# Tokens with four places and a reordered queue, experts that turn theirs on TensorE, the wide weights' split in the second stage, and band attention's token steps in another order

**Profile.** The page is one execution under the profiler, slowest core; times in us unless marked ns, Lnnn a source line. Parts: engine busy times, 40 slices in busy tenths (PEclk is TensorE's granted clock), DMA queues, the critical chain, the costliest instruction groups (busy, mean ns, idle before and its releaser), DMA issues. The chain is left out here.

```text
span 3907.1 us, 77141 instructions
## 1 busy us (share of the span) xinstructions
PE 3115.2 (80%) x30736; PEld 1828.7 (47%) x30736; DVE 2732.7 (70%) x4021; ACT 2313.1 (59%) x4341; POOL 1073.2 (27%) x1851
## 2 busy tenths in 40 slices
PE   6999999778988732888848888988799879988733
PEld 3646464455665431444424454555445544555411
DVE  4748484666777655343438897788878887898678
ACT  3737375575676421322228887688767786788534
POOL 2232321143223133345522222222222221222122
PEclk9999999888988866999979999999999999999966
DMA  3030311255143287354469999999999999999843
GB/s 111 2 108 7 103 41 48 66 181 165 49 137 112 66 245 223 105 146 138 140 189 191 192 193 215 201 188 191 213 188 190 189 206 192 192 192 193 152 143 127
DMA packets 1359641, 579.45 MB, mean 148 GB/s; under 512 B 1213747, under 2 KB 1280819, under 8 KB 1356725
## 3 DMA queue, kind: packets, MB, share of 16 engines
q1 hardware_dynamic: 1355252, 557.74, 65.2%
q0 software_dynamic: 4032, 16.78, 1.3%
HBM read 171.73 MB, written 100.66 MB: 70 GB/s over the span
## 5 line engine op out<-in xcount | busy, mean ns | idle before, releaser
L2140 DVE SCALAR_TENSOR_TENSOR ca_halves<-ca_probs,ca_inv,ca_halves 128x1024 f16<-128x1024 f32 x512 | 655.7, 1281 | 153.3 <-ACT ca_halves L2077 147.4
L2077 ACT ACTIVATE ca_halves<-ca_probs,ca_inv 128x1024 f16<-128x1024 f32 x512 | 585.9, 1144 | 161.3 <-DMA ca_pt<-ca_halves 154.8
L2134 DVE TENSOR_REDUCE ca_neg_max<-banks 128x1 f32<-128x1024 f32 x512 | 624.3, 1219 | 67.8 <-PE banks L1959 67.2
L2069 ACT ACTIVATE ca_probs<-banks,ca_neg_max 128x1024 f32<-128x1024 f32 x512 | 568.0, 1109 | 96.9 <-DVE ca_neg_max L2134 93.1
L1959 PE MATMUL banks<-ca_kt,ca_qt 64*128 64x512 f16 x3072 | 383.6, 383 | 116.9 <-ACT ca_probs L2069 109.5
L1925 POOL TENSOR_SCALAR ca_inv<-ca_total 128x1 f32<-128x1 f32 x512 | 98.2, 192 | 1244.5 <-ACT ca_probs L2069 1244.5
L1979 PE MATMUL banks<-ca_pt,ca_v 128*64 128x256 f16 x6144 | 388.1, 276 | 3.2 <-DMA ca_pt<-ca_halves 2.8
L1979 PEld LDWEIGHTS banks<-ca_pt,ca_v 128*64 128x64 f16 x6144 | 319.3, 110 | 104.8 <-issue 87.4
L1928 POOL TENSOR_TENSOR ca_inv<-ca_inv,ca_minus_one 128x1 f32<-128x1 f32 x512 | 281.0, 549 | 42.6
L1959 PEld LDWEIGHTS banks<-ca_kt,ca_qt 64*128 64x128 f16 x3072 | 133.1, 95 | 307.2 <-issue 121.3
L1940 PE MATMUL banks<-ca_ct,ca_w 128*128 128x512 f16 x768 | 184.3, 392 | 73.0 <-DMA ca_ct<-ctx_part 54.5
(11 more groups left out here) (296 smaller groups left out, 5757.9 us busy)
## 6 DMA issues: line engine op xcount, KB each, us to landing
ca_w<-ca_w_parts SPq DMA_DIRECT2D x32, 768.0 KB, 5.5
wa_x<-in_x SPq DMA_DIRECT2D x32, 256.0 KB, 5.2
wa_ring<-in_x SPq DMA_DIRECT2D x32, 256.0 KB, 3.4
x_after_window_attention<-wa_ring SPq DMA_DIRECT2D x32, 256.0 KB, 2.6
ba_tokens<-wa_tok_turned SPq DMA_DIRECT2D x32, 256.0 KB, 2.8
ba_xt<-ba_tokens SPq DMA_DIRECT2D x32, 256.0 KB, 3.4
ba_ring<-x_after_window_attention SPq DMA_DIRECT2D x32, 256.0 KB, 3.3
ctx_part<-ba_kt SPq DMA_DIRECT2D x8, 1024.0 KB, 6.2
```

The lines of the kernel that those rows point to most:

```text
L2069: act.activation(probs[:, slot, :], scores(i), ACT.Exp, bias=neg_max[:, slot:slot + 1], accum_out=total[:, slot:slot + 1]).then_inc(exped, 1)
L2077: act.activation(halves[:, slot, 0, :], probs[:, slot, :], ACT.Copy, scale=inv[:, slot:slot + 1]).then_inc(split_hi, 1)
L2134: dve.tensor_reduce(out=neg_max[:, slot:slot + 1], in_=scores(i), axis=X_AXIS, op=ALU.max, negate=True).then_inc(maxed, 1)
L2140: dve.scalar_tensor_tensor(out=halves[:, slot, 1, :], in0=probs[:, slot, :], scalar=inv[:, slot:slot + 1], in1=halves[:, slot, 0, :], op0= ...
```

**Old kernel.**

- time, median of 3: 3915.12 us (3907.78 to 3916.45)
- the profiled execution: 3908.85 us, span 3907.1 us
- TensorE (PE) busy: 3115.2 us, 80%
- VectorE (DVE) busy: 2732.7 us, 70%
- ScalarE (ACT) busy: 2313.1 us, 59%
- GpSimd (POOL) busy: 1073.2 us, 27%
- DMA, whole span: 579.45 MB, mean 148 GB/s

**Reference program.**

```python
x = x + window_attention(layernorm(x))           # 16 heads, each token sees 33 neighbours
x = x + block_attention(layernorm(x), ctx, ctx)  # 16 heads, blocks of 128, the own and the block before
x = x + expert_ffn(layernorm(x))
x = x + band_attention(layernorm(x))             # one head of 512, band of 257
x = x + cross_attention(layernorm(x), ctx, ctx)  # 16 heads of 64, all keys; weights wq, wk, wv, wo
x = x + fp8_ffn(layernorm(x))

def expert_ffn(x):
    gate_logits = xs @ Wg
    topw, sel = top_k(gate_logits, 2)
    cw = sum(one_hot(sel, E) * softmax(topw)[..., None], axis=1)
    h = einsum('td,edr->ter', xs, A)             # 8 experts of rank 16
    return einsum('ter,erd->td', h * cw[..., None], B)
```

**Patch.** The tokens of the first stage get three places, those of the other three stages four, with a semaphore for each. The queue reloads a tile's residual ahead of keeping a turned tile. The experts' tokens are turned by TensorE (eight transposes a tile into a bank of PSUM, evicted by ScalarE) instead of by a DMA; for this the output projection there has two banks instead of four, and the last three tiles of a sequence are turned in the next one, ahead of its projection. The loading, splitting and storing of the wide weights moves from band attention to block attention, in the same functions. In block attention the queue no longer waits for the kept context, the first sequence's context is split along the first steps instead of ahead of them, and the next sequence's at later steps. In band attention VectorE makes moments and rows behind the flip's low half instead of ahead of it, and ScalarE takes the high half of a tile one step later.

```diff
...
@@ -167,20 +169,28 @@
-    def __init__(self, sb, sem, tag, n, kept_in, scale=None):
-        self.n, self.scale = n, scale
+    def __init__(self, sb, sem, tag, n, kept_in, scale=None, slots=4):
+        self.n, self.scale, self.slots = n, scale, slots
         self.kept_in = kept_in.rearrange("r (q t c) -> r q t c", q=2, t=NT)
...
-        self.halves = sb(f"{tag}_tok_halves", [P, 2, 2, D], F16)
-        self.turned = sb(f"{tag}_tok_turned", [P, 2, 2 * KC, P], F16)
+        self.halves = sb(f"{tag}_tok_halves", [P, slots, 2, D], F16)
+        self.turned = sb(f"{tag}_tok_turned", [P, slots, 2 * KC, P], F16)
...
         self.high, self.low = sem(f"{tag}_tok_high"), sem(f"{tag}_tok_low")
-        self.turn_done = [sem(f"{tag}_tok_turned{i}") for i in range(2)]
-        self.kept = [sem(f"{tag}_tok_kept{i}") for i in range(2)]
+        self.turn_done = [sem(f"{tag}_tok_turned{i}") for i in range(slots)]
+        self.flipped, self.evicted = sem(f"{tag}_tok_flipped"), sem(f"{tag}_tok_evicted")
+        self.kept = [sem(f"{tag}_tok_kept{i}") for i in range(slots)]
+    def slot(self, b, t):
+        return (NT * b + t) % self.slots
+    def uses(self, b, t):
+        return (NT * b + t) // self.slots
...
@@ -218,19 +228,23 @@
-def tokens_high(act, k, b, t):
-    i = NT * b + t
+def tokens_high(act, k, b, t, by_tensor=False):
+    i, slot = NT * b + t, k.slot(b, t)
     act.wait_ge(k.made, i + 1)
-    if i >= 2:
-        act.wait_ge(k.turn_done[t % 2], 16 * (i // 2))
-    act.activation(k.halves[:, t % 2, 0, :], k.rows[:, t % 2, :], ACT.Copy).then_inc(k.high, 1)
+    if i >= k.slots:
+        if by_tensor:
+            act.wait_ge(k.flipped, i - k.slots + 1)
+        else:
+            act.wait_ge(k.turn_done[slot], 16 * k.uses(b, t))
+    act.activation(k.halves[:, slot, 0, :], k.rows[:, t % 2, :], ACT.Copy).then_inc(k.high, 1)
...
+    slot = k.slot(b, t)
     pool.wait_ge(k.high, NT * b + t + 1)
-    pool.tensor_tensor(k.halves[:, t % 2, 1, :], k.rows[:, t % 2, :], k.halves[:, t % 2, 0, :],
+    pool.tensor_tensor(k.halves[:, slot, 1, :], k.rows[:, t % 2, :], k.halves[:, slot, 0, :],
                        ALU.subtract).then_inc(k.low, 1)
@@ -245,20 +259,48 @@
-    i = NT * b + t
+    i, slot = NT * b + t, k.slot(b, t)
     sp.wait_ge(k.high, i + 1)
     sp.wait_ge(k.low, i + 1)
+    if i >= k.slots:
+        sp.wait_ge(k.kept[slot], 16 * k.uses(b, t))
+    sp.dma_start_transpose(k.turned[:, slot, :, :], k.halves[:, slot, :, :].rearrange("p q d -> p (q d)")
+                           ).then_inc(k.turn_done[slot], 16)
+def tokens_flip(pe, k, b, t, bank):
+    i, slot = NT * b + t, k.slot(b, t)
+    pe.wait_ge(k.high, i + 1)
+    pe.wait_ge(k.low, i + 1)
     if i >= 2:
-        sp.wait_ge(k.kept[t % 2], 16 * (i // 2))
-    sp.dma_start_transpose(k.turned[:, t % 2, :, :], k.halves[:, t % 2, :, :].rearrange("p q d -> p (q d)")
-                           ).then_inc(k.turn_done[t % 2], 16)
-def tokens_keep(sp, k, b, t):
-    sp.wait_ge(k.turn_done[t % 2], 16 * ((NT * b + t) // 2 + 1))
+        pe.wait_ge(k.evicted, i - 1)
+    for c in range(2 * KC):
+        p, at = divmod(c, KC)
+        last = pe.transpose(k.n.psum[:, bank, :].bitcast(F16)[:, c * P:(c + 1) * P],
+                            k.halves[:, slot, p, at * P:(at + 1) * P], k.n.consts.ident_h[:, :])
+    last.then_inc(k.flipped, 1)
+def tokens_evict(act, k, b, t, bank):
+    i, slot = NT * b + t, k.slot(b, t)
+    act.wait_ge(k.flipped, i + 1)
+    if i >= k.slots:
+        act.wait_ge(k.kept[slot], 16 * k.uses(b, t))
+    act.activation(k.turned[:, slot, :, :], k.n.psum[:, bank, :].bitcast(F16).rearrange("p (k c) -> p k c", c=P),
+                   ACT.Copy).then_inc(k.evicted, 1)
+def tokens_keep(sp, k, b, t, by_tensor=False):
+    slot = k.slot(b, t)
+    if by_tensor:
+        sp.wait_ge(k.evicted, NT * b + t + 1)
+    else:
+        sp.wait_ge(k.turn_done[slot], 16 * (k.uses(b, t) + 1))
     sp.dma_start(k.kept_in[b * P:(b + 1) * P, :, t, :],
-                 k.turned[:, t % 2, :, :].rearrange("p (q k) c -> p q (k c)", q=2)).then_inc(k.kept[t % 2], 16)
+                 k.turned[:, slot, :, :].rearrange("p (q k) c -> p q (k c)", q=2)).then_inc(k.kept[slot], 16)
...
@@ -364,32 +406,32 @@
-def stream_rows(sp, n, x_in, x_out, k, before=None, beside=None):
+def stream_rows(sp, n, x_in, x_out, k, before=None, beside=None, by_tensor=False):
+    KEEP = 4 if by_tensor else 2
...
             before(b, follows)
-        for t in range(NT + 2):
+        for t in range(NT + KEEP):
             if t < NT:
...
                 sp.dma_start(tokens_in(x_out, b, t), n.ring[:, t, :]).then_inc(n.stored[t], 16)
-            if 1 <= t <= NT:
+            if 1 <= t <= NT and not by_tensor:
                 tokens_turn(sp, k, b, t - 1)
-            if t >= 2:
-                tokens_keep(sp, k, b, t - 2)
+            if 2 <= t < NT + 2:
                 sp.wait_ge(n.stored[t - 2], 16 * b + 16 * (n.turn + 1))
...
                     load_residual(sp, n, x_in, b + 1, t - 2)
+            if t >= KEEP:
+                tokens_keep(sp, k, b, t - KEEP, by_tensor)
     sequences(sp, sequence)
-    for slot in range(2):
-        sp.wait_ge(k.kept[slot], 16 * (B * NT // 2))
+    for slot in range(k.slots):
+        sp.wait_ge(k.kept[slot], 16 * len(range(slot, B * NT, k.slots)))
...
@@ -500,16 +542,18 @@
-def out_projection_tensor(pe, n, o, b):
+def out_projection_tensor(pe, n, o, b, behind=None):
...
     for t in range(NT):
-        if t >= 4:
-            pe.wait_ge(n.res_ready, NT * b + t - 3)
+        if t >= o.banks:
+            pe.wait_ge(n.res_ready, NT * b + t - o.banks + 1)
         for i, (k, (p, q)) in enumerate((k, term) for k in range(chunks) for term in TERMS):
-            last = pe.matmul(n.psum[:, o.first_bank + t % 4, :], o.ot[p][:, k, t * P:(t + 1) * P], o.wo[q][:, k, :],
+            last = pe.matmul(n.psum[:, o.first_bank + t % o.banks, :], o.ot[p][:, k, t * P:(t + 1) * P], o.wo[q][:, k, :],
                              start=(i == 0), stop=(i == 3 * chunks - 1))
         last.then_inc(o.projected, 1)
+        if behind is not None:
+            behind(t)
...
@@ -823,7 +867,7 @@
         o = OutProjection(ot=ot, wo=wo, projected=sem("wa_out_projected"), bias=bo[:, :], biased=sem("wa_biased"))
-        k = Tokens(sb, sem, "wa", n, dram["ba_tokens"], scale=DH ** -0.5)
+        k = Tokens(sb, sem, "wa", n, dram["ba_tokens"], scale=DH ** -0.5, slots=3)
         full = sb("wa_full", [P, 2, 512], F32)
...
@@ -1048,7 +1095,6 @@
                                      kt[p][:, :, :].rearrange("p k s -> p (k s)")).then_inc(kept, 16)
-                    sp.wait_ge(kept, 32 * (b + 1))
...
@@ -1081,6 +1128,44 @@
                                    pattern=[[0, 2], [-1, P]], channel_multiplier=1).then_inc(ready, 1)
+                def load_wide(m):
+                    if m >= 1:
+                        pool.wait_ge(cw_stored, 32 * m)
...
+                    pool.wait_ge(cw_loaded, 16 * (m + 1))
+                def split_wide(m, i):
+                    full = cw[:, i, :]
+                    if m < 3:
+                        c, half = i // 2, i % 2
+                        out = [cw_parts[p][:, :].rearrange("p (j k c) -> p j k c", k=KC, c=P)[:, 4 * half:4 * half + 4, c, :]
+                               for p in range(2)]
+                        full = full.rearrange("p (j c) -> p j c", c=P)
+                    else:
+                        out = [cw_parts[p][:, i * D:(i + 1) * D] for p in range(2)]
+                    step = 3 * (2 * KC * m + i)
+                    pool.tensor_scalar(out[0], full, WS, 1.0, ALU.mult, ALU.mult).then_inc(cw_step, 1)
+                    pool.wait_ge(cw_step, step + 1)
+                    pool.tensor_scalar(full, full, WS, 1.0, ALU.mult, ALU.mult).then_inc(cw_step, 1)
+                    pool.wait_ge(cw_step, step + 2)
+                    pool.tensor_tensor(out[1], full, out[0], ALU.subtract).then_inc(cw_step, 1)
+                def store_wide(m):
...
+                                           cw_parts[p][:, :]).then_inc(cw_stored, 16)
                 for t in range(NT):
...
@@ -1092,10 +1177,17 @@
                     out_bias_gpsimd(pool, n, o, b)
+                    load_wide(b)
+                    for t in range(NT):
+                        if b + 1 < B and t < NT - 2:
+                            split_low(pool, b + 1, t)
+                        split_wide(b, t)
+                    store_wide(b)
                     if b + 1 < B:
-                        for t in range(NT):
+                        for t in (NT - 2, NT - 1):
                             split_low(pool, b + 1, t)
                     tokens_gpsimd(pool, k, b)
+                pool.wait_ge(cw_stored, 32 * B)
...
@@ -1128,14 +1220,17 @@
                 def sequence(b, ahead):
-                    first = 2 * local.per_tile + 1
+                    steps = [max(2 * local.per_tile + 1 + local.per_tile * t, 17 + 3 * t) for t in range(NT - 2)]
...
```

(111 more changed lines are left out.)

**Effect.** The edit saved 3.4% of the run time.

The changed kernel takes 3780.29 us (median of 4, 3775.71 to 3784.48) against 3913.79 (median of 4; the 3915.12 above is that of the first 3): the ratio is 0.9661, with a 95% interval of 0.9642 to 0.968. The profiled execution has a span of 3774.7 us, 132.4 less than before.

The account below looks back on a forecast made before the run. TensorE was taken to bound the fourth stage where it does not wait. The stage terms 36 + 17 + 8 + 12 = 73 us came off 3915.1, giving 3842 us, 8 times in 10 between 3790 and 3888.

Parts of the forecast that it names:

- The terms for the first and third stage: First stage: less waiting for turned tiles, 8 us; third stage: turning on TensorE at VectorE's pace, less three flips, 12 us.
- the fourth stage's: Fourth stage, band attention: the new order takes back most of TensorE's 54.0 us wait for exponentials, 36 us.
- the second's: Second stage, block attention: 25 us freed, some 8 us taken back by the wide split, leaving 17 us.
- free perhaps 25 us: Second stage, block attention: later context steps and more places for the tokens free perhaps 25 us.
- The take-back by the wide split: Second stage: the wide split on GpSimd delays its token steps at three sequence ends, costing some 8 us.
- The rival, 3930 us: Wide splits slow the second stage, flips lengthen the third, cancelling the gains: near 3930 us; chance of slower 0.07.

**Why the prediction was half right.**

**The main cause.** The kernel is faster, as forecast, but by 133.5 us and not by 73. The largest part comes from the order of band attention's token steps: with that order alone put back the kernel takes 3839.62 us instead of 3780.29, and the fourth stage (band attention) 452.4 us instead of 392.8. In the old order the exponential of a step, its input ready at 1680.42 us, started at 1682.30, behind a token copy for which ScalarE had stood idle 5.62 us; in the new one it starts as soon as its input is ready. The second part is the second stage (block attention), 590.0 to 539.6 us, where new context steps, more places for the tokens and the queue's new order work together. The terms for the first and third stage (8 and 12 us) measured 5.0, which can't be told from none, and 18.0; the two that follow failed, the fourth stage's by 28.5 us and the second's, the larger miss, by 33.4.

**The fourth stage: mechanism right, term mis-sized, 36 us forecast and 64.5 measured.** The prediction took TensorE's wait for exponentials, 54.0 us, as all that the new order could take back, and most of it. The wait itself came out almost on the figure: it fell to 17.9 us, by 36.1. What the step left out is what lies beside that wait in the same loop. Compare the kernel with the order put back (first fence, its fourth stage) with the changed one, each with its whole stage below (window, us, busy us and count of PE, PEld, DVE, ACT, POOL, granted clock, DMA share, GB/s):

```profile
L1657 PE MATMUL banks<-bd_v,bd_pt 128*128 128x512 f16 x264 | 82.1, 468 | 11.3 <-DVE bd_pt L1807 11.1
...
L1647 PE MATMUL banks<-ident,bd_probs 128*128 128x128 f32 x88 | 18.1, 314 | 52.8 <-ACT bd_probs L1717 52.8
...
1482.10:1934.50 452.40, 352.88 (x2100) 177.66 (x2100) 165.47 (x395) 122.66 (x233) 112.51 (x133) 0.89 0.37 101
```

```profile
L1657 PE MATMUL banks<-bd_v,bd_pt 128*128 128x512 f16 x264 | 67.0, 401 | 5.3 <-DVE bd_pt L1803 5.3
...
L1647 PE MATMUL banks<-ident,bd_probs 128*128 128x128 f32 x88 | 16.7, 294 | 17.9 <-ACT bd_probs L1717 17.9
...
1478.40:1871.20 392.80, 333.54 (x2100) 172.70 (x2100) 165.29 (x395) 124.68 (x233) 112.75 (x133) 0.94 0.43 117
```

The wait for exponentials gives 34.9 us, the wait for the flip's low half (VectorE's part of turning the probabilities) 5.8; and the matmuls themselves got shorter, TensorE's busy time in the stage falling from 352.9 to 333.5 us, 15.1 of that in the weighted sums (468 to 401 ns each in the mean) at a mean granted clock of 0.94 instead of 0.89. These three, 34.9 + 5.8 + 19.4 = 60.1, come to the stage's 59.6 us. The page "Perfetto Trace Analysis" of the Trainium skill says under "Matmul Optimizations" that TensorE scales its power with its use, so that matmuls should follow one another in batches; these rows agree, since less waiting went with a higher granted clock.

The prediction gave no term here to the wide split (GpSimd's splitting of cross attention's weights), which leaves this stage. With it alone put back the stage takes 402.6 us instead of 392.8, 6.0 of these 9.8 us behind its last residual; the kernel's time shows no difference (3782.29 us).

With VectorE's order alone put back the kernel took 3806.12 us and the stage 423.9, so ScalarE's lag of one tile and VectorE's order share the gain, 28.5 us for the lag first and 31.1 for the order added to it.

**The second stage: the step "free perhaps 25 us" failed.** The prediction named three waits, ScalarE's for turned tiles (46.4 us) and for context (37.6) and TensorE's for exponentials (50.7), and took 25 us without a working; that is about half of TensorE's. That wait fell to 14.0, by 36.7, and the stage by 50.4. A term for what lies behind the stage's last residual was left out: the last residual starts 23.7 us before the next stage's first load in the kernel before (1346.1 to 1369.8 us) and 15.4 in the changed one (1299.0 to 1314.4), which gives 8.3 us; with two places it is 23.7 again (23.6 with the queue's new order), with the old context schedule 15.7, so it comes with the places. The first stage ends the same way (23.1 us before, 14.9 in the changed kernel). TensorE's busy time fell by 5.9 us (484.6 to 478.7).

The prediction also named the two causes side by side. They do not add: with the old context schedule, and the new places and queue order, the stage takes 575.7 us; with the new schedule, two places and the old queue order 572.9. So either change by itself takes 14.3 or 17.1 us of 590.0; both take 50.4, which is 19 more than the sum. TensorE's wait for exponentials shows 18.0 of these 19 us: from 50.7 before it fell by 2.5 with the new places and queue order alone (48.2), by 16.2 with the new context schedule alone (34.5), and by 36.7 with both (14.0). Where the places alone are new, ScalarE's waits for context grow from 37.6 to 45.5 us; where the schedule alone is new, its waits for turned tiles grow from 46.4 to 53.2. What it no longer waits at the one it waits at the other; the cause is shown no further than by these waits. Both of these kernels also have the wide split in the second stage, which the kernel before has not; its cost, 3.6 us by one pair of traces, is within the spread.

**The take-back by the wide split was priced at 8 us.** VectorE's wait for the row scale in that stage went from 0.7 us without the split to 9.4 with it, but the stage is only 3.6 us longer with it (536.0 to 539.6), less than the 5.4 us by which kernels with the same second stage differ: no cost can be told from these. Moving the split made no measurable difference in the whole: put back into band attention, the kernel takes 3782.29 us.

**The rival, 3930 us, did not come about.** It needed 25 us a sequence from the wide splits; the whole stage differs by 3.6. The flips on TensorE did not lengthen the third stage (182.0 to 164.0 us): they keep TensorE busy 90.6 us there instead of 62.5, but its wait for the weighted hidden rows fell from 70.3 to 27.7 us, and 20.4 us of new waiting for evictions stand against that. No run undid the experts' part by itself; its 18.0 us are read from the two traces.

**What to carry to other kernels.**

A side task that may wait, issued on an engine ahead of a task on the loop's path, puts its wait on the path: look for idle time before the side task while the path's input is already there, and move the side task behind. Such a gain can be larger than the wait row of the bounding engine shows: in band attention that row fell by 34.9 us and the stage by 59.6, since the next wait and the matmuls became shorter too. It is no floor either: in the third stage, where new work came in, TensorE's wait for the weighted hidden rows fell by 42.6 us and the stage by 18.0. Where two causes hold the same engine, undoing one can uncover the other, so size the pair together; and a queue's order must be judged together with the number of buffers behind it: with two places the new order cost 18.5 us in the first stage, with three that stage is no longer than before.

**What the runs showed of the hardware.**

In the kernel with band attention's order put back, TensorE was busy 2.49 us of the 6 from 1698 on, and then ran at a granted clock of 0.50, the 1.2 GHz of its two levels, for 12 us (window, us, busy us and count of PE, PEld, DVE, ACT, POOL, granted clock, DMA share, GB/s):

```profile
1698.00:1704.00 6.00, 2.49 (x12) 1.16 (x12) 2.69 (x9) 0.97 (x3) 1.50 (x2) 0.97 0.55 137
1704.00:1710.00 6.00, 4.53 (x11) 1.63 (x11) 0.69 (x4) 1.47 (x4) 1.80 (x3) 0.50 0.69 153
1710.00:1716.00 6.00, 3.49 (x9) 1.26 (x10) 2.99 (x8) 0.63 (x1) 2.14 (x3) 0.50 0.60 177
1716.00:1722.00 6.00, 6.00 (x26) 2.53 (x25) 2.79 (x7) 2.18 (x4) 3.73 (x5) 0.89 0.90 216
```

A 128x512 matmul of the weighted sum takes 379 ns in the median of both kernels and 634 at the longest.

With the wide split beside it, one VectorE operation got slower and another did not. The first fence is the kernel with the split in the fourth stage, the second the changed one:

```profile
L1796 DVE TENSOR_TENSOR bd_qt<-bd_full,bd_qt 128x512 f16<-128x512 f32 x32 | 30.9, 965 | 58.7 <-ACT bd_qt L1717 58.7
...
L1793 DVE SCALAR_TENSOR_TENSOR bd_v<-banks,bd_v 128x512 f16<-128x512 f32 x32 | 22.1, 690 | 47.0 <-ACT bd_v L1709 47.0
```

```profile
L1792 DVE TENSOR_TENSOR bd_qt<-bd_full,bd_qt 128x512 f16<-128x512 f32 x32 | 22.2, 692 | 66.8 <-ACT bd_qt L1713 66.8
L1789 DVE SCALAR_TENSOR_TENSOR bd_v<-banks,bd_v 128x512 f16<-128x512 f32 x32 | 22.0, 689 | 46.0 <-ACT bd_v L1705 46.0
```

The one that reads two tiles of SBUF takes 965 ns in the mean (1789 at the longest) in the kernel with GpSimd's split and 692 without; the one that reads a bank of PSUM and one tile takes 690 and 689. The page "SBUF — State Buffer" of the Trainium skill says this under "Who interferes with whom": a VectorE instruction with two SBUF inputs contends with a GpSimd instruction that reads SBUF, one with at most one SBUF input, outside the modes that use both ports, does not. The rows agree. It is 8.7 us of VectorE's time, mostly off the path: TensorE's wait for this operation's tile is 9.1 us with the split and 8.7 without.
